# Two bias rows of a graph network's node update, moved from TensorE matmuls to accumulating transfers

**Profile.** How to read it: one execution, slowest core, us unless ns; L and a number is a source line. 1 busy time by engine, 2 the same in 40 slices (tenths; PEclk the granted TensorE clock), 3 DMA queues, 4 the chain that set the end, 5 groups by cost and what they waited for, 6 DMA issues and landing times.

```text
span 2456.4 us, 42584 instructions
## 1 busy us (share of the span) xinstructions
PE 2357.4 (96%) x11377; PEld 1447.4 (59%) x11377; DVE 1951.6 (79%) x5490; ACT 1654.4 (67%) x3585; POOL 1442.7 (59%) x1380
## 2 busy tenths in 40 slices
PE   2699999999999999999999999999997999999997
PEld 1466666666666666666666666666664555555554
DVE  3898898899888899889889889889884556556653
ACT  1587788788778878778778878877774333343432
POOL 2655655555565563465465455455426888888877
PEclk8799999999999999999999999999998999999999
DMA  9444544544454453343444344344334444444442
GB/s 80 95 123 127 127 114 125 127 126 112 126 131 121 114 130 126 119 125 121 126 121 123 122 127 129 109 127 131 106 100 131 132 137 130 132 139 129 128 129 87
DMA packets 294970, 298.76 MB, mean 122 GB/s; under 512 B 122695, under 2 KB 175445, under 8 KB 294924
## 3 DMA queue, kind: packets, MB, share of 16 engines
q1 hardware_dynamic: 254972, 246.57, 34.8%
q0 software_dynamic: 37632, 50.10, 9.6%
q10 hardware_dynamic: 2320, 1.57, 0.3%
HBM read 170.07 MB, written 129.55 MB: 122 GB/s over the span
## 4 chain that ended last, share of the span: by engine, by line
PE 85%; POOL 5%; issue 3%; DMA 3%; DVE 2%; ACT 1%; SPq 1%; POOLq 0%; DVEq 0%; ACTq 0%
PE bank L508 37%; PE bank L519 28%; PE bank L502 11%; PE bank L515 5%; POOL room L1053 3%; POOL out L1060 2%; PE bank L542 2%; PE bank L543 2%; DMA edge_row_scratch<-edge_row 1%; PE bank L541 1%; DVE room L809 0%; DVE nn_stats L795 0%; ACT room L671 0%; POOL room L1050 0%; SPq L334 0%
## 5 line engine op out<-in xcount | busy, mean ns | idle before, releaser
L671 ACT ACTIVATE room<-room,nn_shift,nn_rstd 128x128 f32<-128x128 f32 x1568 | 622.7, 481 | 32.8 <-DVE nn_shift L803 32.8
L508 PE MATMUL bank<-room,W2as 128*128 128x512 f32 x1176 | 545.3, 593 | 1.2 <-DVE room L1010 1.2
L1053 POOL DMA_INDIRECT room<-x,srcidx x196 | 192.6, 983 | 594.4 <-DVE room L809 545.8
L519 PE MATMUL bank<-W2bs,room 128*128 128x128 f32 x3920 | 498.6, 281 | 2.3 <-ACT room L658 1.4
L519 PEld LDWEIGHTS bank<-W2bs,room 128*128 128x128 f32 x3920 | 456.2, 192 | 49.6 <-issue 47.2
L658 ACT ACTIVATE room<-bank,b2a_full 128x512 f32<-128x512 f32 x490 | 324.9, 684 | 231.3 <-PE bank L508 231.3
L658 ACT ACTIVATE room<-bank,cols 128x512 f32<-128x512 f32 x392 | 263.7, 685 | 309.3 <-PE bank L508 230.9
L657 ACT ACTIVATE room<-bank 128x512 f32<-128x512 f32 x588 | 335.7, 589 | 148.4 <-PE bank L502 143.8
L502 PE MATMUL bank<-ident,room 128*128 128x128 f32 x2352 | 349.5, 279 | 76.4 <-ACT room L671 60.4
L502 PEld LDWEIGHTS bank<-ident,room 128*128 128x128 f32 x2352 | 275.6, 142 | 239.3 <-issue 165.5
L795 DVE BATCH_NORM_STATS2 nn_stats<-room 128x6 f32<-128x256 f32 x1176 | 407.4, 414 | 1.1 <-DMA room<-x 1.1
(11 more groups left out here) (80 smaller groups left out, 2711.8 us busy)
## 6 DMA issues: line engine op xcount, KB each, us to landing
x_scratch<-room SPq DMA_DIRECT2D x245, 256.0 KB, 3.5
room<-x SPq DMA_DIRECT2D x196, 256.0 KB, 2.8
out<-room SPq DMA_DIRECT2D x196, 256.0 KB
room<-edge_attr_T SPq DMA_DIRECT2D x98, 256.0 KB, 3.3
room<-same_scratch SPq DMA_DIRECT2D x98, 256.0 KB, 3.6
room<-x_scratch SPq DMA_DIRECT2D x49, 256.0 KB, 3.2
room<-rcount_scratch SPq DMA_DIRECT2D x49, 256.0 KB, 4.4
room<-x,srcidx POOLq DMA_INDIRECT x196
```

What stands on the lines that cost most here:

```text
L508: last = pe.matmul(ps[:, :], weights[:, row, h * P:(h + 1) * P], part[:, :], start=(k == 0), stop=(k == len(parts) - 1))
L519: last = pe.matmul(tile(ps, j), tile(part, j), weights[:, h, :], start=(bias is None and h == 0), stop=(last_of and (bias is None or j == ...
L671: last = act.activation(tile(dst, j), tile(src, j), then, bias=norms.shift[r][:, c:c + 1], scale=norms.rstd[r][:, c:c + 1])
L1053: pool.indirect_dma_start(out=tile(dst, j), out_offset=None, in_=table, in_offset=bass.IndirectOffsetOnAxis(ap=idx[:, j:j + 1], axis=0)).t ...
```

**Timings so far.**

| | before |
|---|---|
| time, median of 3 runs | 2457.78 us (2457.74 to 2459.95) |
| profiled execution, own time | 2458.74 us |
| its span in the trace | 2456.4 us |
| TensorE busy (matmuls) | 2357.4 us, 96% |
| VectorE busy | 1951.6 us, 79% |
| ScalarE busy | 1654.4 us, 67% |
| GpSimd busy | 1442.7 us, 59% |
| chain that ended last | TensorE 85%, GpSimd 5% |

**Reference program.**

```python
# layer 0
h  = maximum(layernorm(x), 0)
u  = relu(concat([h, aggregated]) @ upd_W1 + upd_b1)
x1 = x + _layer_norm(h + (u @ upd_W2 + upd_b2), ln_gamma, ln_beta)
# layer 1
h   = maximum(layernorm(x1), 0)
v   = relu(concat([h, agg, u[batch]]) @ W2a + b2a)
out = x1 + v @ W2b + b2b
```

**Patch.** In both row products of a node group the bias matmul is left out. Two tiles `b2_wide` and `b2b_wide` (128 x 512) are filled once with the two biases. When the transposes of h of group g are done, GpSimd issues a transfer that adds `b2_wide` to `n_xn` in SBUF, and VectorE's addition of `d_ps` waits for it. When the output rows of group g are stored, GpSimd issues a transfer that adds `b2b_wide` to them in HBM. The edges' own products keep their bias matmul.

```diff
+        b2b_wide, b2_wide = (sb(w, [P, TILES, P]) for w in ("b2b_wide", "b2_wide"))
-        free_b = sb("free_b", [P, 3, P])
+        free_b = sb("free_b", [P, 4, P])
...
-        A_STEPS = (-8, max(NG + 9, 4 * (EG + 2), 8 * MAP_TURNS + 2 * (EG + 1)))
+        A_STEPS = (-8, max(NG + 11, 4 * (EG + 2), 8 * MAP_TURNS + 2 * (EG + 1)))
...
@@ first_phase_done
             all_landed(eng, n_out_stored, NG)
+            all_landed(eng, n_out_biased, NG)
...
@@ SyncE: store of the last group, which overlaps the one before
-                        sp.wait_ge(n_out_stored[p.ring(2)], ring_landed(p, 2))
+                        sp.wait_ge(n_out_biased[p.ring(2)], ring_landed(p, 2))
...
@@ TensorE
-                    rows_product(o_ps, B2B, [n_v0T[g.ring(2)], n_v1T[g.ring(2)]], W2bs).then_inc(N["o_ps"], 1)
+                    rows_product(o_ps, None, [n_v0T[g.ring(2)], n_v1T[g.ring(2)]], W2bs).then_inc(N["o_ps"], 1)
...
-                    rows_product(d_ps, UPD_B2, [n_uT[g.ring(2)]], upd_W2s).then_inc(N["d_ps"], 1)
+                    rows_product(d_ps, None, [n_uT[g.ring(2)]], upd_W2s).then_inc(N["d_ps"], 1)
...
@@ VectorE
                     dve.wait_ge(N["d_ps"], g.done)
+                    dve.wait_ge(n_h_biased[g.ring(4)], ring_landed(g, 4))
                     dve.tensor_tensor(n_t[g.ring(2)][:, :], d_ps[:, :], n_xn[g.ring(4)][:, :], ALU.add).then_inc(N["t"], 1)
...
@@ GpSimd, step(i), before the gathers
+                g = i
+                if g.inside(NG):
+                    wait_all(pool, [(N["hT_ps"], g.done)])
+                    pool.dma_start(n_xn[g.ring(4)][:, :], b2_wide[:, :, :].rearrange("p j f -> p (j f)"), accum_op=ALU.add
+                                   ).then_inc(n_h_biased[g.ring(4)], 16)
...
@@ GpSimd, step(i), after the first addition for the edges
+                g = i + -10
+                if g.inside(NG):
+                    pool.wait_ge(n_out_stored[g.ring(2)], ring_landed(g, 2))
+                    pool.dma_start(node_rows(out, g), b2b_wide[:, :, :].rearrange("p j f -> p (j f)"), accum_op=ALU.add
+                                   ).then_inc(n_out_biased[g.ring(2)], 16)
...
@@ GpSimd, once, when the weights are in
+            pool.tensor_copy(b2b_wide[:, :, :], b2b_b.unsqueeze(1).broadcast_to([P, TILES, P])).then_inc(wide_ready, 1)
+            pool.tensor_copy(b2_wide[:, :, :], b2_b.unsqueeze(1).broadcast_to([P, TILES, P])).then_inc(wide_ready, 1)
```

More of the change, by code:

```diff
@@ L128, in build @@
         eps = sb("eps", [P, 1])
-        free_b = sb("free_b", [P, 3, P])
-        gamma_b, beta_b, b2b_b = (free_b[:, k, :] for k in range(3))
+        b2b_wide, b2_wide = (sb(w, [P, TILES, P]) for w in ("b2b_wide", "b2_wide"))
+        free_b = sb("free_b", [P, 4, P])
+        gamma_b, beta_b, b2b_b, b2_b = (free_b[:, k, :] for k in range(4))
         msg_W1s = sb("msg_W1s", [P, 3, P])
@@ L231, in build @@
         n_x_in, n_x1_stored, n_out_stored = slot_sems("n_x_in", 4), slot_sems("n_x1_stored", 8), slot_sems("n_out_stored", 2)
+        n_out_biased, n_h_biased, wide_ready = slot_sems("n_out_biased", 2), slot_sems("n_h_biased", 4), sem("wide_ready")
         A = sems("a", "stats link sd norms xsn xdn s_ps d_ps sT dT m_ps mT sum u_ps uT o_ps xb t that scaled new")
@@ L673, in norm @@
                 return last
-            act.dma_start(free_b[:, :, :], free_rows.rearrange("(o k) f -> o k f", o=1).broadcast_to([P, 3, P])
+            act.dma_start(free_b[:, :, :], free_rows.rearrange("(o k) f -> o k f", o=1).broadcast_to([P, 4, P])
                           ).then_inc(weights_in, 16)
@@ L1129, in _ @@
             pool.wait_ge(weights_in, 16 * N_WEIGHT_DMAS)
+            pool.tensor_copy(b2b_wide[:, :, :], b2b_b.unsqueeze(1).broadcast_to([P, TILES, P])).then_inc(wide_ready, 1)
+            pool.tensor_copy(b2_wide[:, :, :], b2_b.unsqueeze(1).broadcast_to([P, TILES, P])).then_inc(wide_ready, 1)
+            pool.wait_ge(wide_ready, 2)
             pool.wait_ge(map_own_in, 16)
@@ L1193 @@
     arrays["bias_rows_f"] = np.stack([a["L0_gnn_upd_b2"], a["L1_gnn_b2b"]])
-    arrays["free_rows"] = np.stack([a["L0_gnn_ln_gamma"], a["L0_gnn_ln_beta"], a["L1_gnn_b2b"]])
+    arrays["free_rows"] = np.stack([a["L0_gnn_ln_gamma"], a["L0_gnn_ln_beta"], a["L1_gnn_b2b"], a["L0_gnn_upd_b2"]])
     for k in ("msg_W1", "msg_W2", "upd_W1", "upd_W2"):
```

**Outcome.** The kernel now needs 3.0% less time.

The kernel got faster: 2386.76 us (median of 4 runs, 2383.53 to 2387.43) against 2458.86 us on the same chip, a ratio of 0.9703 with a 95% interval of 0.9686 to 0.9720. The profiled execution took 2383.53 us, its span 2381.8 us.

The account below looks back on a forecast made before the run. TensorE was taken to bound the node steps, with VectorE close behind at about 8.6 us a step. Savings of 75 to 100 us less some 5 us gave likeliest 2,385 us, range 2,345 to 2,540.

Parts of the forecast that it names:

- 75 to 100 us from the steps: Node phase: 0.4 to 0.5 us saved in each of 196 steps, 75 to 100 us in all.
- the ends: Some 5 us given back: last biased row at the phase's end and two wide copies at the start.
- The price of a bias matmul: TensorE, node steps: each matmul holds it 0.31 us; 392 removed give 122 us if nothing else limits.
- VectorE comes next: Node steps: 8.2 us busy plus the square root's 0.36 us wait lets a step fall to about 8.6 us.
- GpSimd's room: Eight added issues in four steps, 0.97 us and some 0.3 us gap each, take 10.3 of 13 us slack.
- The strongest case for slower: An accumulating issue holds GpSimd 2 us, not 1.3; each step grows 0.7 us, time 2,600 us; slower at 0.33.
- The load: Transfer engines go from 42% to about 80% busy; 512 KB a step take 1.8 us, twice that if accumulating.
- the landing within a step: The add to h is wanted about one step after its transposes; a plain store lands in 3.5 us.

**Why the prediction was right, and which of its terms were not.**

**The main cause.** The kernel got 3% faster because TensorE filled every step of the node phase and two bias matmuls left it: steps went from 9.02 to 8.52 us, 98.1 us in 195. It did not get more because VectorE took over the pace at 8.52 us a step, and because both ends of the phase got longer and gave back 22.2 us. The forecast of 2,385 us met 2386.76 us with the right mechanism, but the closeness is in part luck. It counted 75 to 100 us from the steps and 5 us back for the ends: the steps gave the upper end, and the ends took four times as much.

**The price of a bias matmul (0.31 us, 122 us in all, if nothing else limits): too low.** It was read as the time from the matmul's start to the next product's start. With one of the two matmuls taken out, and TensorE still busy in 399.5 us of 400, the step fell from 9.02 to 8.50 us, so one is worth 0.52 us. The instructions on both sides of it also hand over 0.1 us sooner each once it is gone. For the other matmul the same stretch of the timeline took 3.16 us with it and 2.65 us without. TensorE's busy time a step says the same: 9.08 us with both matmuls, 8.58 with one, 8.05 with none (busy share from 840 to 1240 us times the step from 890 to 1,650 us). Two are so worth about 1.0 us a step, some 200 us in all. That the kernel without either matmul and without transfers gained 123.6 us in its steps looks like the predicted 122 and is not: about 0.4 us a step of the 1.0 went into a new wait of TensorE for ScalarE's normalized rows (24.8 us of 532). This limit, at 8.38 us a step, the prediction did not name. The low price did no harm to the forecast, whose steps were set by VectorE's limit.

**VectorE comes next, at about 8.6 us: right for the changed kernel, by terms that moved against each other.** The number was 8.2 us of busy time plus 0.36 us for the wait for the square root. The step of 9.17 us under it came from a count of 58 in one window, where first and last start give 9.09 (9.02 over the whole phase, which lasts to 1868.6 us and not to about 1,780). The busy time hardly changes by that. But the root's wait did not stay: it fell from 20.9 us to 0.4 of 532. In its place the busy time grew: VectorE was busy in 394.4 us of 400 after, 8.4 us a step, and the chain that ended last has 49% of VectorE, 3% without the transfers. The growth is in one instruction, the addition of beta to x, whose mean went from 0.91 to 1.31 us. It takes 0.67 us, and longer only when an addition of GpSimd runs beside it. Two cases from the kernel after, VectorE and GpSimd (start and us), a short one beside a transfer's issue and a long one beside an addition:

```profile
900.76 1.06 POOL L1099 DMA_DIRECT2D out<-b2b_wide  x1
...
901.91 0.67 DVE L957 TENSOR_TENSOR room<-room,free_b 128x512 f32<-128x512 f32 x1
...
909.74 1.73 POOL L1054 TENSOR_TENSOR room<-room,free_b 128x512 f32<-128x512 f32 x1
...
910.19 1.84 DVE L957 TENSOR_TENSOR room<-room,free_b 128x512 f32<-128x512 f32 x1
```

Between 150 and 1,700 us that happened to 88 of 181 of these additions after (1.6 to 2.2 us each) and to 45 of 171 before (0.8 to 1.7 us). None of 93 that met only an issue of a transfer, or nothing, took over 0.7 us. GpSimd used to wait 190 us of 532 for VectorE, which held it at one place of each turn of four steps; with the transfers it has hardly any wait left, and its additions fall on VectorE's more often. The Trainium skill, in "GPSIMD Engine Reference", section "Specifications", has the two engines share their SBUF interfaces, with contention for VectorE instructions "in a 2-port perf mode or with two SBUF inputs". By that rule, the trace agrees: the additions from PSUM and one tile kept 0.68 us throughout. The addition that read one tile and a column stretched too (1.02 us in the mean); no trace shows which mode it ran in.

With both transfers left out the mean was 0.92 us again; with that one addition made to read one tile, and all transfers in place, it was 1.02 us, and from 890 us on the step was 8.45 us, against 8.54 in the changed kernel and 8.44 without transfers. So from there on the stretched addition explains nearly all that the transfers cost. Before 890 us they cost twice as much (8.70 us a step against 8.48), though the addition's mean is the same in both stretches (1.31 and 1.30 us). There VectorE waited 13.7 us for stores of output rows, 2.4 us without the transfers, and in the chain such a store took 5.3 to 8.2 us to land. Of the 25.5 us that the transfers cost in all steps, some 10 us fit these waits; no run took them away alone.

**The second half of the change bought nothing.** With h's bias alone moved, the kernel took 2369.3 us (ratio 0.9613 to 0.9645), with both 2386.8 us (0.9686 to 0.9720). The second matmul's 0.5 us went where TensorE no longer set the pace (steps of 8.50 and 8.52 us; without any transfer they would have been 8.38), and the transfer to the output rows lengthened the stretch to the second phase from 42.8 to 53.7 us.

**GpSimd's room (eight issues of 0.97 us and 0.3 us of gap, 10.3 us, just fit): right, with nothing to spare.** An issue took 1.03 and 1.05 us. GpSimd's waits for VectorE fell from 190 to 3.8 us in 532; it was nearly full, and no compute engine waited for it from 840 to 1372 us. With VectorE's addition shortened, the chain ran over GpSimd's own issues for some 100 us. The strongest case for slower, an issue of 2 us, did not happen.

**The load (from 42% to about 80%, an accumulating transfer at twice a plain one) and the landing within a step: right.** The engines were 86% busy; an accumulating transfer used 1.79 us of the 16 engines in the mean, a plain one of the same size 0.78 us, 2.3 times; h's landed in 4.6 us at the median, against 3.5 us for a plain store. Plain transfers of the same bytes left the steps at 8.39 us, so the bytes written cost nothing. What the accumulating kind costs beyond that, by its own load or by GpSimd's issues, is not told apart; from 890 us on it is next to nothing once VectorE's addition is shorter, before 890 us it is not.

**The ends (some 5 us): too low, 22 us.** With the transfers added and the matmuls kept, the kernel took 2477.1 us against 2460.2, with steps no longer than before. At the start, VectorE waits 38.8 us for h's first transfer, since GpSimd is held 42.4 us by a list for its scatters before it issues the transfer; in the kernel before VectorE stood 30.4 us in these first steps too, for another load. With h's transfer issued ahead of the scatters in the first eight steps the time was 2378.6 us, 8 us less, and the first output addition came 4 us sooner. At the end, the last group overlaps the one before, so four transfers wait for each other: store, add, store, add. The last three as they are issued after:

```profile
1785.00 0.86 POOL L1099 DMA_DIRECT2D out<-b2b_wide  x1 [3.70 <-DMA out<-room]
1788.99 0.33 SPq L419 DMA_DIRECT2D out<-room  x1
...
1791.30 0.86 POOL L1099 DMA_DIRECT2D out<-b2b_wide  x1 [5.44 <-DMA out<-room]
```

The prediction counted one more transfer at the end; there are two, of some 4 to 5 us each. With h's transfer only, the stretch from the last output addition to the second phase was 42.8 us, as before. No run took the overlap away.

**What to carry to other kernels.**

Price an instruction on the full engine by the stretch between its neighbours with and without it, not by its own start to the next start. Then take each part of a change by itself against the next limit: here the first matmul's removal gave 0.52 us a step, and the second, paid for with another transfer, gave nothing and cost at the end. An engine that is busy nearly all the time need not be the one that sets the pace: without the transfers VectorE was busy in 383 us of 400 and had 3% of the chain. Work moved to an engine with slack can still slow the engine that sets the pace, if it moves that engine's other instructions onto the same moment.

**What the runs showed of the hardware that was not expected.**

- A bf16 bias matmul of 3 x 512 among f32 products cost TensorE 0.50 to 0.52 us, at the full granted clock, though the next product started 0.31 us after it.
- VectorE's f32 addition of two SBUF tiles of 128x512 took 0.67 us alone or beside the issue of a transfer, and 1.6 to 2.2 us beside a GpSimd addition, which itself stretched from a mean of 1.28 to 1.53 us. With one tile and a column it took 0.46 to 0.50 us alone and up to 2.15 us beside one.
- An accumulating transfer of 256 KB took 1.79 us of all 16 engines in the mean, a plain one 0.78 us. The one within SBUF took 1.40 us by the run that had it alone; the one into HBM is so estimated at 2.18 us.
